# Expert biases and gates as bf16 products of three exact parts, and one 384-column evacuation

**Profiler page.** One profiled execution on the slowest core, in us unless ns is written; L12 is line 12 of the kernel. 1 busy time (PEld: TensorE's weight loads), 2 busy tenths in 40 slices (PEclk: granted clock), 3 DMA queues, 4 the chain that ended last, 5 costly groups with the idle time before them and its releaser, 6 DMA issues. The chain is left out here.

```text
span 240.0 us, 5568 instructions; the slowest of 8 cores (236.7 to 240.0 us)
## 1 busy us (share of the span) xinstructions
PE 218.1 (91%) x1642; PEld 193.4 (81%) x1642; DVE 213.2 (89%) x867; ACT 163.4 (68%) x515; POOL 130.7 (54%) x259
## 2 busy tenths in 40 slices
PE   7998999899979999999997998979997898897996
PEld 6986787789758888797877886977896897896895
DVE  3589999999999999999999999999999999603684
ACT  2346887767756995877875979766744788554471
POOL 3821999954403766253973666873703686548100
PEclk9999999999999999999999999999998899999999
DMA  4792000000000000000000000000000000000000
GB/s 117 171 290 80 1 1 3 1 4 1 0 0 3 1 3 1 3 0 0 1 4 0 4 11 0 4 0 0 4 0 0 15 1 0 3 0 1 3 11 11
DMA packets 3635, 4.53 MB, mean 19 GB/s; under 512 B 643, under 2 KB 3213, under 8 KB 3606
## 3 DMA queue, kind: packets, MB, share of 16 engines
q1 hardware_dynamic: 3174, 3.87, 5.9%
q10 hardware_dynamic: 432, 0.31, 0.5%
HBM read 3.92 MB, written 0.26 MB: 17 GB/s over the span
## 5 line engine op out<-in xcount | busy, mean ns | idle before, releaser
L572 DVE MATCH_REPLACE8 WORK<-TOPV,WORK 128x48 f32<-128x48 f32 (+29 forms) x180 | 76.5, 432 | 0.0
L564 DVE MAX8 TOPV<-WORK 128x8 f32<-128x48 f32 (+29 forms) x180 | 70.8, 436 | 0.0
L1071 PE MATMUL pO<-VX,PT 128*128 128x128 f32 x320 | 46.6, 278 | 0.7
L1028 PE MATMUL pS<-KT,QB 128*128 128x128 f32 (+24 forms) x116 | 40.2, 428 | 4.7 <-ACT S L800 3.4
L1071 PEld LDWEIGHTS pO<-VX,PT 128*128 128x128 f32 x320 | 40.9, 192 | 2.0 <-ACT PT L835 1.9
L1059 PE MATMUL pT<-minus_ident,WORK 128*128 128x128 f32 x252 | 37.2, 279 | 1.4 <-ACT WORK L827 1.2
L471 POOL TENSOR_TENSOR rsum<-ORAW,minus_one 128x4 f32<-128x4 f32 x15 | 15.2, 1012 | 40.4 <-ACT ORAW L840 40.4
L491 POOL TENSOR_TENSOR fu<-fa,fc 128x128 f32<-128x128 f32 x39 | 17.9, 458 | 31.6 <-ACT fc L902 26.7
L1059 PEld LDWEIGHTS pT<-minus_ident,WORK 128*128 128x128 f32 x252 | 32.4, 193 | 3.2 <-ACT WORK L827 2.9
L835 ACT ACTIVATE PT<-pT 128x128 f32<-128x128 f32 (+3 forms) x64 | 27.9, 437 | 10.1 <-PE pT L1059 8.8
L800 ACT ACTIVATE S<-pS 128x80 f32<-128x80 f32 (+29 forms) x58 | 23.4, 404 | 12.7 <-PE pS L1029 12.7
(11 more groups left out here) (175 smaller groups left out, 452.0 us busy)
## 6 DMA issues: line engine op xcount, KB each, us to landing
w_w<-in_w SPq DMA_DIRECT2D x3, 832.0 KB
w_wmod_cols<-in_wmod_cols ACTq DMA_DIRECT2D x2, 128.0 KB, 4.0
xres<-in_x SPq DMA_DIRECT2D x4, 64.0 KB, 2.9
out<-osum SPq DMA_DIRECT2D x4, 64.0 KB, 1.5
xin<-in_x SPq DMA_DIRECT2D x1, 192.0 KB, 5.0
w_wmod_rows<-in_wmod_rows SPq DMA_DIRECT2D x1, 128.0 KB
xin<-in_x SPq DMA_DIRECT2D x1, 64.0 KB, 2.7
w_ident<-in_ident SPq DMA_DIRECT2D x1, 64.0 KB, 3.3
```

What stands on the lines that cost most here:

```text
L564: dve.max(TOPV[:, slot, k, 8 * r:8 * r + 8], src[:, slot, k, 0:n]).then_inc(s["search"], 1)
L572: dve.match_replace(out=WORK[:, slot, k, 0:n], in_to_replace=TOPV[:, slot, k, 8 * r:8 * r + 8], in_values=src[:, slot, k, 0:n], imm_value= ...
L1028: pe.matmul(bank[:, 0:wide], QB[:, j, :, :], KT[:, g, 0:wide], start=True, stop=False)
L1071: ins = pe.matmul(pO[:, VW * k:VW * k + VW], PT[:, H % 2, P * c:P * c + P], VX[:, c, k % NG, :], start=c == 0, stop=c == blocks - 1)
```

**Old kernel.**

| what | value |
|---|---|
| time, median of 3 runs | 241.0 us (240.46 to 242.37) |
| span of the profiled execution, slowest core (core 2) | 240.0 us |
| spans of the eight cores in it | 236.7 to 240.0 us, granted clock 0.993 to 1.000 |
| VectorE busy, 20 to 100 us of the span | 79.35 of 80 us |
| VectorE busy, 100 to 190 us | 89.94 of 90 us |
| busy from 190 to 215 us | TensorE 22.86, VectorE 18.05, ScalarE 17.41, GpSimd 15.50 of 25 us |
| busy from 215 to 240 us | TensorE 20.52, VectorE 13.40, ScalarE 11.75, GpSimd 6.79 of 25 us |
| three evacuations of a tile on ScalarE (fa, fc, fr) | about 0.37, 0.36 and 0.28 us each |

**Computes.**

```python
scores = softmax(xf @ gate_w.T)                      # T x 8
_, idx = top_k(scores + gate_b, 2)
rw = zeros(T, 8).at[rows, idx].add(scores[rows, idx])
h = silu((einsum('td,edh->teh', xf, w1) + b1) * (einsum('td,edh->teh', xf, w3) + b3))
y = einsum('te,ted->td', rw, einsum('teh,ehd->ted', h, w2) + b2)
z = silu((xf @ sw1 + sb1) * (xf @ sw3 + sb3)) @ sw2 + sb2
x = x + gb * (y + z)
```

**Change tried.**

- b1 and b3 are split into three bf16 parts that add up to the f32 value, transposed once (step 3) into `biasT`; a bf16 product of 256 columns with a one-hot `pickb` puts both biases of a tile into PSUM, and the w1 and w3 products accumulate on it.
- The router's scores are split into three bf16 parts on GpSimd (five small instructions, `split_scores`); VectorE masks the three parts in one instruction. The transpose of the gate rows and the gate products, those of the tail too, are bf16 with one pass. `rwT` is evacuated twice, to bf16 and f32.
- One ScalarE copy of 384 columns (`fe`) takes the place of fa, fc and fr.
- The zeroing of columns 128 to 511 of E1 and WORK by GpSimd moves from step 0 to behind steps 1, 5 and 9, one block of 128 at a time. `sel` is cast to bf16 on GpSimd in step 4.

```diff
-SLOTS_LATE = (2, 1, 1, 0, 1, 0, 2)
+SLOTS_LATE = (2, 1, 1, 0, 1, 0, 0, 2)
...
-CHUNK_WORK = {... (7, 0): (('router', 0),), ...
+CHUNK_WORK = {... (7, 0): (('router', 0),), (7, 2): (('split', 0),), ... (11, 1): (('split', 1),), ... (14, 1): (('router', 2), ('split', 2)) ...
-BESIDE = {... 7: ((4, 'scale', 0), (19, 'logits', 0), (30, 'route', 0)), ...
+BESIDE = {... 7: ((4, 'scale', 0), (19, 'logits', 0), (24, 'route', 0)), ...
...
+            def split_scores(c):
+
+                pool.wait_ge(s["rexp_done"], c + 1)
+                pool.wait_ge(s["route"], ROUTE * c + 3)
+                pool.tensor_scalar(rscore[:, :], rexp[:, :], rinv[:, :], 1.0, ALU.mult, ALU.mult).then_inc(s["split"], 1)
+                pool.wait_ge(s["split"], SPLIT * c + 1)
+                pool.tensor_copy(rparts[:, 0, :], rscore[:, :]).then_inc(s["split"], 1)
+                pool.wait_ge(s["split"], SPLIT * c + 2)
+                pool.tensor_tensor(rlow[:, :], rscore[:, :], rparts[:, 0, :], ALU.subtract).then_inc(s["split"], 1)
+                pool.wait_ge(s["split"], SPLIT * c + 3)
+                pool.tensor_copy(rparts[:, 1, :], rlow[:, :]).then_inc(s["split"], 1)
+                pool.wait_ge(s["split"], SPLIT * c + 4)
+                pool.tensor_tensor(rparts[:, 2, :], rlow[:, :], rparts[:, 1, :], ALU.subtract).then_inc(s["split"], 1)
...
-                dve.scalar_tensor_tensor(out=rw[0:w, 0:E], in0=rexp[0:w, :], scalar=rinv[0:w, :], in1=rhit[0:w, 1, :],
-                                         op0=ALU.mult, op1=ALU.mult).then_inc(s["route"], 1)
+                for _ in range(SPLIT_TURNS):
+                    yield
+                dve.wait_ge(s["split"], SPLIT * (c + 1))
+                dve.tensor_tensor(rw[0:w, 0:PARTS * (E + 1)].rearrange("p (i e) -> p i e", e=E + 1)[:, :, 0:E], rparts[0:w, :, :],
+                                  rhit[0:w, 1, :].unsqueeze(1).to_broadcast([w, PARTS, E]), ALU.mult).then_inc(s["route"], 1)
...
+                act.activation(rwTb[:, c % 2, 0:w], MID[:, 0:w], ACT.Copy).then_inc(s["rwT_done"], 1)
                 act.activation(rwT[:, c % 2, 0:w], MID[:, 0:w], ACT.Copy).then_inc(s["rwT_done"], 1)
...
-                after(act, s["u_done"], T - 1)
-                act.activation(fa[:, T % 2, 0:w], F[:, T % 2, 0:w], ACT.Identity, bias=col("b1", t, 1))\
-                    .then_inc(s["a_done"], 1)
-                act.activation(fc[:, T % 2, 0:w], F[:, T % 2, P:P + w], ACT.Identity, bias=col("b3", t, 1))\
-                    .then_inc(s["c_done"], 1)
+                after(act, s["v_done"], T - 1)
+                act.activation(fe[:, T % 2, :], F[:, T % 2, 0:3 * P], ACT.Copy).then_inc(s["a_done"], 1)
...
-                pe.transpose(MID[:, 0:w], rw[0:w, :], ident[0:w, 0:w]).then_inc(s["rwT_full"], 1)
+                pe.matmul(MID[:, 0:w], rw[0:w, :], identb[0:w, 0:w], start=True, stop=True).then_inc(s["rwT_full"], 1)
...
-                pe.matmul(F[:, T % 2, 0:w], W["w1"][:, tile], h2T[:, c % 2, 0:w], start=True, stop=True)
-                pe.matmul(F[:, T % 2, P:P + w], W["w3"][:, tile], h2T[:, c % 2, 0:w], start=True, stop=True)
-                pe.matmul(F[:, T % 2, 2 * P:2 * P + w], W["sel"][:, tile], rwT[:, c % 2, 0:w], start=True, stop=True)\
+                pe.matmul(F[:, T % 2, 0:2 * P], biasT[:, :], pickb[:, 2 * t:2 * t + 2].unsqueeze(2).to_broadcast([P, 2, P]),
+                          start=True, stop=False)
+                pe.matmul(F[:, T % 2, 0:w], W["w1"][:, tile], h2T[:, c % 2, 0:w], start=False, stop=False)
+                pe.matmul(F[:, T % 2, P:P + w], W["w3"][:, tile], h2T[:, c % 2, 0:w], start=False, stop=True)
+                pe.matmul(F[:, T % 2, 2 * P:2 * P + w], selb[:, tile], rwTb[:, c % 2, 0:w], start=True, stop=True)\
                     .then_inc(s["gate_full"], 1)
...
-                pe.matmul(tail_bank(t, 2, w), W["sel"][:, P * t:P * t + P], rwT[:, FINAL % 2, 0:w], start=True, stop=True)\
+                pe.matmul(tail_bank(t, 2, w), selb[:, P * t:P * t + P], rwTb[:, FINAL % 2, 0:w], start=True, stop=True)\
                     .then_inc(s["tail_gate"], 1)
```

More of the change, by code:

```diff
@@ L43 @@
 HELD = 8
+PARTS = 3
 def tile_of(s, k):
@@ L105 @@
 SLOTS_IN = {7: (0, 0, 0, 2), 8: (1, 1, 1, 1), 9: (1, 0, 0, 0), 10: (1, 1, 2, 1), 11: (1, 1, 1, 3), 12: (1, 2, 2, 1), 13: (1, 4, 0, 1), 14: (1, 0, 1, 4), 15: (2, 2, 0, 1)}
-SLOTS_LATE = (2, 1, 1, 0, 1, 0, 2)
+SLOTS_LATE = (2, 1, 1, 0, 1, 0, 0, 2)
 KEEP_BUSY = {('c', 0): 6, ('x', 0): 1, ('h', 0): 3, ('k', 0): 2, ('hidden', 2): 5, ('norm', 2): 8, ('hidden', 1): 4, ('hidden', 0): 4, ('hidden', 3): 3, ('out', 3): 2, ('norm', 3): 3, ('route', 0): 5, ('rows', 0): 3, ('route', 1): 3, ('rows', 1): 3, ('t', 0): 3, ('t1', 0): 2, ('t2', 0): 2, ('s3', 0): 1, ('s5', 0): 1, ('s9', 0): 2, ('s10', 0): 2, ('s11', 0): 2, ('scores', 13): 1, ('scores', 14): 1, ('scores', 15): 1, ('scores', 16): 1, ('scores', 17): 1, ('scores', 18): 1, ('scores', 19): 1, ('scores', 20): 1, ('scores', 21): 1, ('scores', 22): 1, ('scores', 23): 1, ('scores', 24): 1, ('scores', 25): 1, ('scores', 26): 1, ('scores', 27): 1}
-CHUNK_WORK = {(5, 2): (('project', 0),), (6, 0): (('root', 0),), (6, 3): (('norm', 0),), (7, 0): (('router', 0),), (9, 1): (('project', 1),), (9, 3): (('root', 1),), (10, 1): (('norm', 1),), (10, 3): (('router', 1),), (13, 1): (('project', 2),), (13, 2): (('root', 2),), (14, 0): (('norm', 2),), (14, 1): (('router', 2),), (15, 1): (('gather', 12), ('gather', 13)), (15, 3): (('gather', 14),)}
@@ L114 @@
-BESIDE = {1: ((4, 'inputs', 0),), 6: ((22, 'norm', 0),), 7: ((4, 'scale', 0), (19, 'logits', 0), (30, 'route', 0)), 9: ((29, 'norm', 1),), 10: ((8, 'scale', 1),), 11: ((0, 'logits', 1), (17, 'route', 1)), 12: ((9, 'finish', 0),), 14: ((0, 'norm', 2), (9, 'scale', 2), (13, 'logits', 2), (16, 'route', 2), (29, 'finish', 1))}
+CHUNK_WORK = {(5, 2): (('project', 0),), (6, 0): (('root', 0),), (6, 3): (('norm', 0),), (7, 0): (('router', 0),), (7, 2): (('split', 0),), (9, 1): (('project', 1),), (9, 3): (('root', 1),), (10, 1): (('norm', 1),), (10, 3): (('router', 1),), (11, 1): (('split', 1),), (13, 1): (('project', 2),), (13, 2): (('root', 2),), (14, 0): (('norm', 2),), (14, 1): (('router', 2), ('split', 2)), (15, 1): (('gather', 12), ('gather', 13)), (15, 3): (('gather', 14),)}
@@ L117 @@
+BESIDE = {1: ((4, 'inputs', 0),), 6: ((22, 'norm', 0),), 7: ((4, 'scale', 0), (19, 'logits', 0), (24, 'route', 0)), 9: ((29, 'norm', 1),), 10: ((8, 'scale', 1),), 11: ((0, 'logits', 1), (17, 'route', 1)), 12: ((9, 'finish', 0),), 14: ((0, 'norm', 2), (9, 'scale', 2), (13, 'logits', 2), (16, 'route', 2), (29, 'finish', 1))}
 SLOTS_FIRST = ()
@@ L169, in pieces @@
         after_search = (("probs", TILES * LAST + 2), ("probs", TILES * LAST + 3), ("values", LAST),
-                        ("project", FINAL), ("root", FINAL), ("norm", FINAL), ("router", FINAL))
+                        ("project", FINAL), ("root", FINAL), ("norm", FINAL), ("router", FINAL), ("split", FINAL))
         for i, piece in enumerate(after_search):
@@ L184 @@
 COLS = {"cT": 1, "bq": 1, "bk": 1, "bv": 1, "b1": FT, "b3": FT, "headmask": QH, "own": QH, "identq": QL, "cmask": QL,
-        "gb": E, "iota": E}
+        "gb": E, "iota": E, "pick": 2 * FT}
 COL_AT = {name: sum(list(COLS.values())[:i]) for i, name in enumerate(COLS)}
@@ L192, in group_rows, with blocks_of @@
     return slice(QH * DH * g, QH * DH * (g + 1))
+ZEROED_BEHIND = (1, 5, 9)
+def blocks_of(st):
+    return st * STEP_QUERIES // P
 def after(eng, sem, value):
@@ L246, in build_program @@
         b2_gb = sb("b2_gb", [P, D])
+        selb = sb("selb", [P, FT * P], BF16)
+        bias_parts = sb("bias_parts", [P, P], BF16)
+        bias_low = sb("bias_low", [P, 2 * FT])
+        biasT = sb("biasT", [P, P], BF16)
+        pickb = sb("pickb", [P, 2 * FT], BF16)
         xin = sb("xin", [P, NQ, D])
@@ L291, in build_program @@
         rhit = sb("rhit", [P, 2, E])
-        rw = sb("rw", [P, P])
+        rscore = sb("rscore", [P, E])
+        rlow = sb("rlow", [P, E])
+        rparts = sb("rparts", [P, PARTS, E], BF16)
+        rw = sb("rw", [P, P], BF16)
         rwT = sb("rwT", [P, 2, P])
-        fa = sb("fa", [P, 2, P])
-        fc = sb("fc", [P, 2, P])
+        rwTb = sb("rwTb", [P, 2, P], BF16)
+        fe = sb("fe", [P, 2, 3 * P])
         fu = sb("fu", [P, 2, P])
         ft = sb("ft", [P, 2, P])
-        fr = sb("fr", [P, 2, P])
         fh = sb("fh", [P, 2, P])
@@ L319, in build_program @@
             scores scopied search nmax e1_done e2_done p_done  pt_full pt_evac pv_done o_evac rsum_done rown_done
-            norm_done ot_done OT_evac y_full norm2 xn2_done ln2T_full h2T_done log_full route rexp_done rw_done
+            norm_done ot_done OT_evac y_full norm2 xn2_done ln2T_full h2T_done log_full route rexp_done rw_done bias_step bias_split bias_full biasT_done sel_cast split
             rwT_full rwT_done
-            gate_full a_done c_done u_done t_done t1_done r_done v_done h_done w2_done y2_full fin_done
```

(95 more changed lines are left out.)

**Estimate beforehand.** VectorE's search was to bound the kernel to about 208 us, then TensorE's product order and VectorE's elementwise work. 241.0 - 0.7 (tail) + 0.1 (later gate rows) = 240.4 us, range 239.0 to 242.2 us.

**After the run.** New time over old: 1.0245, so slower.

The changed kernel takes 247.5 us (247.2 to 247.8, 4 runs) against 241.7 us for the kernel before in the same comparison: a ratio of 1.0245, 95% interval 1.0204 to 1.0286. It is slower by 5.8 us. The forecast was 240.4 us, with a range up to 242.2.

What follows compares the result with a forecast made beforehand.

Steps and rivals of the forecast that it cites:

- The sum: Whole kernel: 241.0 us less 0.7 us gained in the tail plus 0.1 us for later gate rows, giving 240.4 us.
- the strongest way to the other side: In the search: in-order GpSimd hands over three splits late, VectorE waits 1 us for each, 243.4 us; slower by over 1% 0.12.
- Nothing but VectorE's own work and waits: Up to about 208 us: VectorE's search sets the pace, waiting only about 0.2 us on scores from 16 us on.
- The tail was to gain 0.7 us and lose 0.1: After the search: 13 cheaper gates give TensorE 1.4 us, VectorE takes 0.7 us; later gate rows cost some 0.1 us.
- the loss of 0.1 us: In the tail: three more turns and five GpSimd instructions use up about 0.9 us of gate-row slack, costing some 0.1 us.
- where 0.2 was forecast: In the tail: the first of VectorE's two waits for the gates ends two gates later than it could, 0.2 us.
- half an f32 product's time for a bf16 one: On TensorE: an f32 product takes two passes, 0.22 us per gate; a bf16 one costs half, 0.11 us.
- A tile in a slot was to stay even on TensorE: Per tile: the gate gives back 0.11 us and the bias product takes 0.11 us or somewhat more.
- ScalarE's gain: In the search: ScalarE gets back about half a microsecond in each of 39 tiles, none of it on the path.

**Why the prediction was wrong.**

The kernel became slower, 247.5 us against 241.7, where 240.4 us and no change within 1% were forecast. The main cause is one hand-over. The split of chunk 0's scores stood in GpSimd's order behind attention outputs that waited for ScalarE, and VectorE, which has no spare time in the search, waited 4.2 us for it. With the split moved ahead alone, the kernel took 243.0 us.

- **The sum held nothing for the three score splits that GpSimd hands to VectorE inside the search.** This step failed. The late hand-over was named only as the strongest way to the other side, at 1 us for each of three chunks, 243.4 us, with a 12% chance of slower. The three are not alike: two cost VectorE nothing at the mask, one cost 4.2 us. What would have told them apart was the order on GpSimd: in the kernel before, its attention outputs of step 6 start at 72.28 us on core 0, behind 7.89 us of idle time. They take 2.0 us, and the split would follow, about 1.4 us, so parts not before 75.7 us, while VectorE wrote the gate rows at 73.18 us. That alone is an estimate of 2.5 us of wait. The change also lets VectorE come to the mask 0.8 us sooner (its routing of chunk 0 begins at turn 24 in place of 30), which makes 3.3 us: just the wait that was measured with the zeroing put back. The remaining 0.9 us came with the zeroing.
- **Nothing but VectorE's own work and waits was counted up to the end of the search.** The prediction held nothing for the three extra turns of VectorE in chunk 2. They made TensorE wait 2.74 us in place of 1.21 with the experts' tiles still to do, and the copy of the last attention outputs came 2.2 us later behind the search. With the turns left out alone: 244.1 us.
- **Moving the zeroing** was not in the sum at all. It is as many bytes as before, but as a place in line it put 2.8 us of memsets ahead of a subtraction that TensorE needed, TensorE's clock fell behind that wait on six cores, and VectorE then waited for the router's products inside the search. With the zeroing back in step 0 alone: 244.8 us.
- **The tail was to gain 0.7 us and lose 0.1.** Right in kind, mis-sized: it gained 1.15 us. Counted from the maximum of the logits (223.70 us before on core 2, 229.90 after on core 0), the gate rows were written at 3.23 us against 2.72, but the transpose ran at 3.90 in both, as TensorE was busy until then: the loss of 0.1 us did not come. VectorE's first multiplication with a gate began at 4.88 us against 5.36, 0.48 sooner where 0.2 was forecast. From there to the last addition it took 8.05 us against 8.72. The estimate took half an f32 product's time for a bf16 one. For a single gate between f32 products that is right: the gate and the product behind it took 0.33 us in place of 0.44. In the tail gates stand in groups, and there each took a quarter, 0.06 us against 0.22. The Trainium skill ("TensorE: Matmul & The Clock Gate", section "Wait — 56ns, not 53.3ns?") gives 55.6 ns from start to start for 128 columns at the full clock; these rows agree.
- **A tile in a slot was to stay even on TensorE.** Right: from the first product of a tile behind the search to the next tile's it took 0.89 us before (208.80 to 209.69) and 0.88 us after (217.88 to 218.76). ScalarE's gain was half of what was forecast, 10 us of busy time over 39 tiles, about a quarter of a microsecond each. That it would move nothing agrees with the runs: with all three placements undone no step of the search became shorter but step 7, where the routing moved.

With all three placements undone the kernel took 239.3 us against 242.1 for the kernel before. That is not the worth of the new arithmetic alone. As a mean of the cores the span fell by 2.1 us: 1.15 us in the tail, 0.8 us in step 7 of the search by the earlier routing, and 0.2 us between them. The earlier routing was a gain that the prediction did not name; it was not run by itself.

**What to carry to other kernels.**

When work is moved from a saturated engine to an idle one, the question is not whether that engine has time but what stands in front of the piece in its fixed order, and what those pieces wait for: GpSimd idled for 3.9 us with the split ready, and VectorE waited 4.2 us for it. Give each hand-over its own row before and after, one for each place at which it occurs, because a helper called in four places has four different neighbours. An engine off the path still has to arrive at the end of the saturated stretch without a backlog, so a delay late in that stretch (step 14 of 16 here) is paid. One in the middle is paid where the saturated engine soon needs its result: VectorE waited 0.8 us for the router behind a clock drop at 132 to 140 us, and for nothing behind one at 76 to 84 us.

**What the runs showed of the hardware.**

- Behind waits of 2.1 us and 2.7 us in which TensorE did nothing, its clock fell to 1.2 GHz for some microseconds, on six and on all eight cores; two cores with the same wait of 2.1 us kept 2.4 GHz. What that costs depends on where it falls. With only the split moved ahead, the core with a drop at 128 us took 1.0 us longer for the search than those without, those with one at 60 us too 1.8 to 2.1 us. In the kernel before, the two cores with a drop at 184 to 188 us needed 10.3 us from the end of the search to the reciprocal, the others 9.0. In the run with the split moved ahead, the turns left out and the zeroing put back, four cores had one drop near 184 us and needed 9.4 to 9.7 us from the end of the search to the reciprocal, where the cores without it needed 8.7: 0.8 to 1.0 us. The fifth core with a drop had it at 68 to 76 us and lost nothing by it, in the search or behind. Of the 2.7 us that the three turns cost in that stretch, some 1 us is then the clock, and the rest the later start of the tiles; that division is worked out from these cores and was not run by itself.
- The cost of a bf16 product depends on what follows. Among their like four gates took 0.06 us each, but the f32 product behind them took 0.28 us to the next one's start in place of 0.22 (234.62 to 234.90). So a single gate between f32 products gives back not 0.16 but 0.11 us: with the product behind it it took 0.33 us (218.43 to 218.76) in place of 0.44.
